# The second layer's two norms: mean subtraction and product moved from GpSimd to VectorE

### What does this kernel compute?

```
x = x + tanh(g_xattn[0]) * attention0(layernorm(x), ctx, mask)     # first layer
x = x + tanh(g_ffn[0])   * experts0(layernorm(x))                  # 8 experts, top-p weights
# second layer, where the change acts: x is (32, 64, 256)
n = layernorm(x)                            # (x - mean) / sqrt(var + 1e-5)   -> xn3
p = softmax(where(mask, n @ ctx.T / 16, -1e30))
x = x + tanh(g_xattn[1]) * (p @ ctx)
n = layernorm(x)                            #                                 -> xn4
x = x + tanh(g_ffn[1]) * experts1(n)        # 4 experts, silu(gate) * up, down
```

### What does the change do?

GpSimd keeps only the power (variance + eps) to the -0.5, in the slots where it was, and signals it by a semaphore of its own. The subtraction of the mean and the product with that power are issued by VectorE, one slot later in its list: slot -1 for xn3 and slot 5 for xn4. Everything else is as before.

```diff
--- before.py
+++ after.py
@@ -144,7 +144,7 @@
             gate_used up_used h_hi h_split down_done dve_step pool_step
             d0_loaded d1_loaded dw_hi dw_split xt3_done ctxT_done sc_done sc_masked
             c_exp pT_ready pT_done read_done xn4T xn4_hi xn4_split cx0_loaded cx1_loaded
-            d_yevac d_yT d_out xn3_ready xn4_ready xn3T cxT ln3_in ln4_in out0_stored out1_stored
+            d_yevac d_yT d_out xn3_ready xn4_ready xn3T cxT ln3_in ln4_in pow3_done pow4_done out0_stored out1_stored
             mask_m_loaded bd_ready""".split()
         s = {n: sem(n) for n in names}
 
@@ -591,15 +591,11 @@
                 pool.tensor_tensor(p_parts[:, g % 4, 1, :, :], p32[:, g % 2, :, :], p_parts[:, g % 4, 0, :, :],
                                    ALU.subtract).then_inc(s["plo_done"], 1)
 
-            def late_norm(t, kind):
+            def late_pow(t, kind):
 
                 pool.wait_ge(s[f"ln{3 + kind}_in"], t + 1)
-                st.link(pool.tensor_tensor(crs[:, kind, :], cve[:, kind, :], minus_half[:, 0:2], ALU.pow))
-                if t:
-                    pool.wait_ge(s[f"xn{3 + kind}T"], t)
-                for u in range(2):
-                    pool.tensor_scalar((xn3, xn4)[kind][:, u, :], x_res[:, 2 * t + u, :], cmv[:, kind, u, 0:1],
-                                       crs[:, kind, u:u + 1], ALU.subtract, ALU.mult).then_inc(s[f"xn{3 + kind}_ready"], 1)
+                pool.tensor_tensor(crs[:, kind, :], cve[:, kind, :], minus_half[:, 0:2], ALU.pow
+                                   ).then_inc(s[f"pow{3 + kind}_done"], 1)
 
             def weigh_pv(n):
 
@@ -627,9 +623,9 @@
                         weigh_pv(n - 1)
                     for t, r in late_at(n, i):
                         if r == 4:
-                            late_norm(t, 1)
+                            late_pow(t, 1)
                         if r == -2:
-                            late_norm(t, 0)
+                            late_pow(t, 0)
                     if (n % 2, i) == (1, 7) and q + 2 < NPAIR:
                         cut_qk(q + 2, 0)
                     if n % 2 == 0 and n and i < 3 and q + 1 < NPAIR:
@@ -1345,6 +1341,14 @@
                     st.link(dve.bn_aggr(cmv[:, kind, u, :], cstat[:, kind, u, :]))
                 dve.tensor_scalar(cve[:, kind, :], cmv[:, kind, :, 1], EPS, None, ALU.add).then_inc(s[f"ln{3 + kind}_in"], 1)
 
+            def late_norm(t, kind):
+                dve.wait_ge(s[f"pow{3 + kind}_done"], t + 1)
+                if t:
+                    dve.wait_ge(s[f"xn{3 + kind}T"], t)
+                for u in range(2):
+                    dve.tensor_scalar((xn3, xn4)[kind][:, u, :], x_res[:, 2 * t + u, :], cmv[:, kind, u, 0:1],
+                                      crs[:, kind, u:u + 1], ALU.subtract, ALU.mult).then_inc(s[f"xn{3 + kind}_ready"], 1)
+
             def late_masks(t):
 
                 if t == 0:
@@ -1444,11 +1448,15 @@
                         if r == -2:
                             late_stats(t, 0)
                             late_masks(t)
+                        elif r == -1:
+                            late_norm(t, 0)
                         elif r == 2:
                             late_masked(t)
                         elif r == 4:
                             late_attend(t)
                             late_stats(t, 1)
+                        elif r == 5:
+                            late_norm(t, 1)
                         elif r == 7:
                             late_x_low(t)
                     e = late_cut_at(n, i)
```

### What did one profiled run look like?

One profiled execution on the slowest core, in us unless ns is written; L12 is line 12 of the kernel. 1 busy time (PEld: TensorE's weight loads), 2 busy tenths in 40 slices (PEclk: granted clock), 3 DMA queues, 4 the chain that ended last, 5 costly groups with the idle time before them and its releaser, 6 DMA issues. The chain is left out here.

```text
span 870.8 us, 30114 instructions
## 1 busy us (share of the span) xinstructions
PE 779.9 (90%) x11511; PEld 723.5 (83%) x11511; DVE 674.5 (77%) x2353; ACT 595.7 (68%) x1298; POOL 625.2 (72%) x649
## 2 busy tenths in 40 slices
PE   3466689999999999999999999999999998778876
PEld 2344489999999999999999999999999988667766
DVE  3675778888888888888888888888888865867653
ACT  3366868778787877878787778787877843434432
POOL 4265638787979797888888887979796753666651
PEclk9856789999999999999999999999999999999999
DMA  7579998879899888878899888797889662210002
GB/s 231 165 164 234 243 217 200 142 140 155 145 160 148 147 162 148 162 140 170 142 163 150 161 150 161 142 153 154 141 157 149 112 115 75 72 39 14 26 26 73
DMA packets 319541, 123.00 MB, mean 141 GB/s; under 512 B 274716, under 2 KB 312612, under 8 KB 319396
## 3 DMA queue, kind: packets, MB, share of 16 engines
q1 hardware_dynamic: 318656, 120.53, 72.1%
q10 hardware_dynamic: 740, 0.54, 0.2%
HBM read 45.53 MB, written 8.39 MB: 62 GB/s over the span
## 5 line engine op out<-in xcount | busy, mean ns | idle before, releaser
L591 POOL TENSOR_TENSOR p_parts<-p,p_parts 128x512 f16<-128x512 f32 x256 | 296.6, 1159 | 114.9 <-ACT p_parts L710 104.9
L583 POOL TENSOR_TENSOR hp_lo<-th_ga_h,hp_hi 128x512 f16<-128x512 f32 x136 | 157.7, 1160 | 56.1 <-ACT hp_hi L732 52.8
L850 PE MATMUL psG<-xT,w_gu 128*128 128x128 f16 x3072 | 193.5, 220 | 3.0 <-DVE th_ga_h L1286 2.6
L850 PE MATMUL psU<-xT,w_gu 128*128 128x128 f16 x3072 | 194.0, 220 | 0.1
L850 PE MATMUL psY<-w_dn,hp_hi 128*128 128x256 f16 x1024 | 182.2, 273 | 4.5 <-POOL hp_lo L583 4.5
L850 PEld LDWEIGHTS psG<-xT,w_gu 128*128 128x128 f16 x3072 | 176.3, 98 | 7.4 <-DVE th_ga_h L1286 4.9
L850 PEld LDWEIGHTS psU<-xT,w_gu 128*128 128x128 f16 x3072 | 177.7, 98 | 1.0 <-DVE th_ga_h L1294 0.2
L710 ACT ACTIVATE p_parts<-p 128x512 f16<-128x512 f32 x256 | 160.6, 627 | 6.8 <-DMA p_turn<-p_parts 6.3
L1210 DVE CUSTOM_DVE_ANT_0 ps<-ps,mask_in 128x256 f32<-128x256 f32 x256 | 104.2, 448 | 55.3 <-PE ps L850 54.3
L850 PE MATMUL psY<-w_dn,hp_lo 128*128 128x256 f16 x512 | 139.9, 273 | 0.0
L702 ACT ACTIVATE p<-ps,exp_bias 128x256 f32<-128x256 f32 x256 | 107.1, 469 | 47.1 <-DVE exp_bias L1214 46.1
(11 more groups left out here) (180 smaller groups left out, 1077.5 us busy)
## 6 DMA issues: line engine op xcount, KB each, us to landing
mask_in<-in_mask_Bx2048x_ff SPq DMA_DIRECT2D x32, 256.0 KB, 3.1
part_scratch<-parts SPq DMA_DIRECT2D x16, 384.0 KB, 3.8
q_stack<-part_scratch SPq DMA_DIRECT2D x62, 96.0 KB
k_stack<-part_scratch SPq DMA_DIRECT2D x62, 96.0 KB
stage<-in_L_ffn_gate_w SPq DMA_DIRECT2D x8, 512.0 KB, 4.9
stage<-in_L_ffn_up_w SPq DMA_DIRECT2D x8, 512.0 KB, 4.9
stage<-in_L_ffn_down_w SPq DMA_DIRECT2D x8, 512.0 KB, 4.3
p_turn<-p_parts SPq DMA_TRANSPOSE x256, 3.6
```

The source lines that it names most:

```text
L583: pool.tensor_tensor(hp_lo[:, u % 2, :], hb32[:, u % 2, :], hp_hi[:, u % 2, :], ALU.subtract).then_inc(s["h_split"], 1)
L591: pool.tensor_tensor(p_parts[:, g % 4, 1, :, :], p32[:, g % 2, :, :], p_parts[:, g % 4, 0, :, :], ALU.subtract).then_inc(s["plo_done"], 1)
L850: return pe.matmul(out_, lhsT, rhs, start=start, stop=stop, skip_group_check=shares_bank)
```

### How long did it take before?

| | us |
|---|---|
| median of 3 runs (870.4 to 872.4) | 871.92 |
| the profiled execution | 872.53 |
| its span | 870.8 |
| TensorE matmul busy | 779.9 (90%) |
| VectorE busy | 674.5 (77%) |
| ScalarE busy | 595.7 (68%) |
| GpSimd busy | 625.2 (72%) |

### What happened to the run time?

The edit saved 1.4% of the run time.

The changed kernel takes 859.88 us (median of 4 runs, 859.09 to 860.59) against 872.16 us for the kernel before in the same comparison: a ratio of 0.9863, 95% interval 0.9846 to 0.9880, or 12.3 us less. A later comparison on one chip gave 861.0 against 872.48 us, ratio 0.9867 (0.9842 to 0.9891). The profiled execution has a span of 857.6 us.

A forecast was written before the change was run, and what follows sets the result against it. The prediction took a loop of waits through the engines to bound the second layer; gains of 10 to 14 and perhaps 3 us, less 2 us, were summed as 10 to 15, about 12, giving 860 us, range 854 to 867.

The forecast's parts named there:

- a loop of waits: Second layer, last 150 us: each 15.6 us round is a loop through the engines, TensorE busy only 15 to 18 of 20 us.
- 8 times 1.2 to 1.7 us, 10 to 14 us: Second layer's xn4: whole 1.7 us sooner against 1.2 to 1.4 us idle, claimed to save 10 to 14 us.
- perhaps 3 us: Of TensorE's 6.5 us wait before xn3 and 6.4 us before hp_lo, perhaps 3 us would be saved.
- 2 us given back by VectorE: VectorE takes on 10 to 15 us of work; weight cuts and attention sum come some 0.6 us later a round.
- 0.3 us for a half of xn on VectorE: One normalised half on VectorE was to take about 0.3 us, at most 0.476 us.
- a VectorE queue that becomes the loop: In all 16 norms VectorE waits for the power, delaying up's product and next sum over 1 us each; 876 us; slower 0.05.

### Why was the prediction right, and where its terms were off?

The forecast was 860 us with faster at 0.92; 859.88 us was measured. The direction, the range, the size and the mechanism hold. Inside the sum one gain was put too high, two gains and the price too low, and they cancelled: that it came out within 0.2 us is luck. (Its terms, 10 to 14, 3 and -2 us, add up to 11 to 15 us; "about 12" lies low in that.)

**The main cause.** Before, GpSimd made the power, then two slow halves of xn (1.2 us each, 2.4 us a pair, up to 4.0 us), then hp_lo, the low half of the experts' hidden values, in that order, and TensorE needed first xn and then hp_lo. The change takes the halves out of that queue, so both come earlier. TensorE's waits for xn and hp_lo fell from 22.7 to 6.5 us; its waits for VectorE's gate product rose from 1.6 to 7.5 us. The early xn alone is not enough: when GpSimd was given 2.4 us of idle work ahead of hp_lo, with xn still made by VectorE, the kernel took 872.2 us, ratio 1.0007 to the kernel before, no gain at all. With the same idle work behind hp_lo it took 863.1 us. An earlier hp_lo bought with a later xn is not enough either: with hp_lo moved ahead of xn in the kernel before, it took 880.6 us against 871.5 us.

**Right: the second layer is bound by a loop of waits, with TensorE partly idle.** TensorE's work in a round with cuts (one in which the second layer's weights are also split into high and low halves) is 12.1 us before and after; the round fell from 15.6 to 14.2 us. Of the 13.4 us between the two profiles from the second layer's first norm to the end, 8.6 us are idle time of TensorE that has gone.

**Mis-sized: "for xn4 8 times 1.2 to 1.7 us, 10 to 14 us".** The term took how much sooner xn4 would be whole, though TensorE had stood idle for only 9.8 us before all eight xn4. Making xn4 alone on VectorE saved 5.4 us (ratio 0.9943, interval 0.9923 to 0.9963), and that includes the earlier hp_lo behind it. Under the whole change three rounds with cuts gained 1.4 us each, the one ahead of them lost 0.3 us, and the two behind them gained only 0.6 and 1.0 us.

**Mis-sized, and argued wrongly: "perhaps 3 us" for xn3 and hp_lo together.** xn3 alone on VectorE saved 3.8 us, and it was hp_lo's place in the queue that decided whether there was a gain, 9.1 us between 2.4 us of idle work of GpSimd ahead of it and behind it. hp_lo's place mattered in one more way: in three rounds of the kernel before it stood beside cr, a small VectorE product in the chain of the attention, and cr took 0.80 us instead of 0.16. The 6.4 us that the waits charged to hp_lo were what the wait for xn had left visible. With the xn wait gone and hp_lo still late, they became 15.0 us.

**Missed: the clock.** In the first round of the kernel before, TensorE was busy for 1.77 of 4 us and its granted clock then fell to 0.51 and 0.64 for the next 4 us, about 1.7 us of work. Behind the last xn4, after a wait of 2.64 us, it fell again and cost another 1.7 us. In the kernel after it stays at 1.00 in both places. The two together are 3.4 us, a quarter of the 13.4 us between the two profiles, and the forecast has no term for them. They are not a rival to the waits: each fall comes behind TensorE's waits for GpSimd. That every execution of the kernel before has both is not shown, since it was profiled once.

**Mis-sized: 2 us given back by VectorE.** This is the term that balanced the others. TensorE's waits for the gate product rose by 5.9 us, from 1.6 to 7.5 us. When VectorE made every half twice, 11.7 us of added work cost 10.5 us, 1.7 us of them by a fall of the clock. That is the price of VectorE's time on top of the change; what the 17.2 us of new VectorE instructions cost in the change itself no run isolates.

**Missed: the two engines hold each other up.** The forecast took 0.3 us for a half of xn on VectorE, with 0.476 us as an upper bound. It is 0.40 us alone (a pair, overlapping, 0.73 us), but beside hp_lo a pair took 1.50 to 1.56 us in five rounds, with a half of up to 1.24 us. Making hp_lo wait for xn4 brought these pairs to 0.73 us and the kernel to 857.35 us beside 861.0 us for the changed kernel on the same chip.

**The rival, a VectorE queue that becomes the loop and ends at 876 us,** named a mechanism that is there: VectorE is busy for 12.90 of 14.2 us (91%) in a round with cuts, against 11.52 of 15.6 us before. It was outweighed: TensorE's waits for xn and hp_lo fell by 16.2 us, and those for the gate product, which it would have lengthened, rose by 5.9 us.

### What carries over to other kernels?

Two results that leave one in-order engine one after the other, for the same reader, can hide each other in a list of waits. Here the first took the blame; the wait for the second, 6.4 us on the list, became 15.0 us once the first was gone. So look at what stands behind the slow instruction in its own queue before crediting the instruction. When work moves from GpSimd to VectorE, check which GpSimd instructions then run beside it, and try a wait that keeps them apart: here it cost one semaphore wait and gave another 3.7 us. Read the granted clock beside the waits: a wait that is followed by a fall of the clock costs more than its own length, here 1.7 us more each time. And when the receiving engine becomes the one that sets the pace, look for other work to send the other way: four weight cuts moved to the now idle GpSimd gave 3.1 us between medians, though with intervals that overlap.

### What did the runs show of the hardware that was not expected?

A VectorE instruction of 128x256 float32, SBUF to SBUF with two per-partition scalars, takes 0.40 us alone (a pair 0.73 us) and up to 1.24 us if it starts just behind the start of a GpSimd subtraction of 128x512 (hp_lo, 1.16 us). In the kernel after, the eight held pairs started 0.06 to 0.58 us behind hp_lo and all ended 0.46 to 0.48 us after it, about the time of their second half; five pairs that started 0.90 us behind it took 0.73 us, as alone. A product of two 128x2 tiles in SBUF, 0.16 us alone, took 1.16 us beside that subtraction and 2.10 us beside one of 128x1024, ending with it both times. As two 128x1 products with a per-partition scalar it took 0.46 us beside the same subtraction. So a small instruction is not safe because it is small. What separates the 128x1 tensor_scalar, which was not held, from the 128x256 one, which was, has not been tested. GpSimd is held as well: its pair of halves took 2.43 us in most rounds before and 4.01 us in rounds where VectorE cut the weights beside it (two SBUF inputs).

The Trainium skill's page "SBUF — State Buffer", section "Who interferes with whom", says that VectorE's second port pair is shared with GpSimd under an exclusive lock, and that a VectorE instruction with two SBUF inputs contends with a GpSimd instruction that reads SBUF. For cr the trace agrees: it ended at 789.27 us and the hp_lo beside it at 789.25 us. The same section of the Trainium skill says that tensor_scalar can enter a two-port mode when its operands meet conditions, and that whoever issues first then holds the pair for the whole instruction while the other is fully blocked. Beside hp_lo the trace agrees; beside GpSimd's own tensor_scalar it does not: with GpSimd's two 128x256 operations (2.47 us) started 0.04 us ahead, VectorE's pair took only 0.98 us and ended before the first of them.

On GpSimd a tensor_scalar of 128x256 took 1.22 us and a tensor_tensor of 128x512 1.16 us: per element the operation with per-partition scalars cost twice as much. On VectorE the two are near each other, 0.40 us for the tensor_scalar of 128x256 and 0.68 us for a tensor_tensor of 128x512 with one input in PSUM.
